# Five dense chunks moved from stage 0 to stage 2 of a five-stage graph kernel, with one buffer of table rows there

## The edit

Stage 0 keeps one chunk a turn, with `dst_sums`, `dst_operand` ahead of its second half and `dst_result` behind it. Stage 2 gets one chunk a turn. Since its `dbuf` then holds the chunk, all own rows of stage 2 go through `xdg`: the rows of group g - 1 are stored before those of group g are loaded. Own statistics come ahead of the source rows in every turn, and the loads' counts follow. `dense_relu(lambda: root(DC))` makes ScalarE take the square root for the next chunk in the middle of the product pair. The five chunks after stage 3 stay.

```diff
 SyncE, stage 0
                 dense_store()
-                next_chunk()
                 if g < G - 1:
                     x_store(0, g, xd0[g % 2])
-                dense_store()
 SyncE, stage 2
-            dense_stored()
-            x_load(2, 1, 1)
 
             for g in range(G):
                 if g > 0:
-                    x_store(2, g - 1, xd[(g - 1) % 2])
-                    if g < G - 1:
-                        x_stored()
-                        x_load(2, g + 1, (g + 1) % 2)
-            x_store(2, G - 1, xd[0])
-            boundary_store(xt[0], bx)
-            x_stored()
-            x_load(3, 0)
+                    x_store(2, g - 1, xdg)
+                    x_stored()
+                    x_load(2, g)
+                next_chunk()
+                if g == G - 1:
+                    x_store(2, g, xdg)
+                    boundary_store(xt[0], bx)
+                    x_stored()
+                    x_load(3, 0)
+                dense_store()
 TensorE, stage 0
                 if g < G - 1:
                     dense_relu()
-                    dense_lin()
                     lin_dst(sums_at(0, g), tmpA, GU)
-                    dense_relu()
 TensorE, stage 2
             for g in range(G):
+                if g > 0:
+                    sage(GU)
+                dense_lin()
+                lin(Y, g * GC, GU, W_SELF, BROW_L2)
                 if g == G - 1:
+                    boundary_sums(Y)
                     sage(GU)
-                lin(Y, g * GC, GU, W_SELF, BROW_L2)
-                if 0 < g < G - 1:
-                    sage(GU)
-            boundary_sums(Y)
-            sage(GU)
-            boundary_sage()
+                    boundary_sage()
+                dense_relu()
 ScalarE, stage 0
                 if g < G - 1:
                     root(DC)
-                    dense_relu()
-                    root(DC)
-                    dense_lin()
                     root(GC)
                     see.add("nb_a")
+                    dense_relu(lambda: root(DC))
                     for u in range(GU):
                         unit()
-                    root(DC)
-                    dense_relu()
-                    root(DC)
 ScalarE, stage 2
             for g in range(G):
-                if g == G - 1:
+                if g > 0:
                     sage(g - 1)
+                dense_lin()
+                root(DC)
+                root(GC)
                 root(GC)
                 lin(GU, at(Y, g * GC), at(Xs, g * GC), "e", n_e)
-                root(GC)
-                if 0 < g < G - 1:
-                    sage(g - 1)
-            see.add("o")
-            sage(G - 1)
-            boundary_sage()
+                if g == G - 1:
+                    see.add("o")
+                    sage(G - 1)
+                    boundary_sage()
+                dense_relu(lambda: root(DC))
 VectorE, stage 0
                 if g < G - 1:
                     chunk_norm()
                     src_sums(g)
+                    dst_sums(g)
+                    dst_operand(g)
                     chunk_scales()
                     chunk_relu()
                     chunk_first()
-                    dst_sums(g)
-                    dst_operand(g)
-                    chunk_lin()
-                    chunk_norm()
                     dst_result(g)
-                    chunk_scales()
-                    chunk_relu()
-                    chunk_first()
 VectorE, stage 2
             for g in range(G):
+                if g > 0:
+                    own_result(g - 1)
+                chunk_lin()
+                chunk_norm()
+                own_scales(g)
                 src_scales(2, g)
                 src_first(g)
-                if g == G - 1:
-                    own_result(g - 1)
-                own_scales(g)
-                if g == G - 1:
-                    own_first(g)
                 add_positive(cols(Xs, g), GU)
                 scan(Y, g, True)
-                if 0 < g < G - 1:
-                    own_result(g - 1)
-                if g < G - 1:
-                    own_first(g)
                 scale_sums(g, s_hs)
...
+                chunk_scales()
+                chunk_relu()
+                chunk_first()
```

More of the change, by code:

```diff
@@ L1088, in sage @@
                     if u + VU < GU:
-                        normed(at(tmpB), at(xd[g % 2]), n_a[g % 2], UC * (u + VU), UC).then_inc(s_h, 1)
+                        normed(at(tmpB), at(xdg), n_a[g % 2], UC * (u + VU), UC).then_inc(s_h, 1)
                     unit()
@@ L1158, in _ @@
                     unit(1)
[L1159 to L1162, removed]
                     root(DC)
@@ L1794, in _ @@
                     mark("st")
[L1795 to L1799, removed]
                     chunk_norm()
@@ L1835, in _ @@
                 chunk_relu()
-                if g < G - 1:
-                    chunk_first()
+                chunk_first()
             def own_scales(g):
-                dve.wait_ge(s_xl[g % 2], 32 * ((G if g % 2 == 0 else 0) + g // 2 + 1))
-                dst_scales(xd[g % 2], n_a[g % 2])
+                dve.wait_ge(s_xl[0], 32 * (G + g + 1))
+                dst_scales(xdg, n_a[g % 2])
+                first_units(tmpB[:, :, :], xdg, n_a[g % 2], "a")
             def own_result(g):
-                add_positive(xd[g % 2], GU)
+                add_positive(xdg, GU)
@@ L1845, in own_result @@
                 mark("xu")
-            def own_first(g):
-                first_units(tmpB[:, :, :], xd[g % 2], n_a[g % 2], "a")
             boundary_scales()
             for g in range(G):
+                if g > 0:
[3 more added lines that the diff above has]
+                own_scales(g)
                 src_scales(2, g)
                 src_first(g)
-                if g == G - 1:
-                    own_result(g - 1)
-                own_scales(g)
-                if g == G - 1:
-                    own_first(g)
@@ L1859, in _ @@
                 add_positive(cols(Xs, g), GU)
                 scan(Y, g, True)
-                if 0 < g < G - 1:
-                    own_result(g - 1)
-                if g < G - 1:
-                    own_first(g)
                 scale_sums(g, s_hs)
[L1866 to L1876, removed]
+                if g == G - 1:
+                    mark("ct")
+                    boundary_local(blocal, Y, 2)
+                    boundary_total(blocal)
+                    v.tensor_scalar(bs[:, 0, :], blocal[:, :], b_invdeg, None, ALU.mult).then_inc(s_hv, 1)
+                    see.add("hv")
+                    own_result(g)
+                    dve.wait_ge(s_xb, 32)
+                    used(v.scalar_tensor_tensor(bx, result()[0:P, 0:D], 0.0, bx, ALU.max, ALU.add))
+                    all_used()
+                    mark("xu")
+                    mark("st")
@@ L1878, in dst_next @@
+                chunk_scales()
+                chunk_relu()
+                chunk_first()
             def dst_next(g):
-                dve.wait_ge(s_xl[0], 32 * (G + 3 + g + 1))
+                dve.wait_ge(s_xl[0], 32 * (2 * G + g + 1))
                 dst_scales(xdg, n_a[0])
@@ L1886, in _ @@
             all_used()
-            dve.wait_ge(s_xs, 32 * G * 3)
-            chunk_first()
             for g in range(G):
@@ L1946, in _ @@
                 scale_sums(g, s_hs)
-                dve.wait_ge(s_xl[g % 2], 32 * ((2 * G + 3 if g % 2 == 0 else 2) + g // 2 + 1))
+                dve.wait_ge(s_xl[g % 2], 32 * ((3 * G if g % 2 == 0 else 0) + g // 2 + 1))
                 step(v.tensor_tensor(xd[g % 2][:, :, :], xd[g % 2][:, :, :], cols(Xs, g), ALU.add))
```

## The program it belongs to

```python
h = relu(LN(x)); d = rsqrt(deg + 1)                       # block 0, graph convolution
x = x + seg((h @ W0.T)[src] * (d[src] * d[dst])) + (h @ W0.T) * d * d + b0
h = relu(LN(x))                                           # block 1, edge MLP
x = x + relu(seg(h[src] + edge_attr) @ W1 + b1) @ W2 + b2
h = relu(LN(x))                                           # block 2, own rows and mean of neighbours
x = x + relu(h @ W_self + (seg(h[src]) / max(deg, 1)) @ W_neigh + b)
h = relu(LN(x))                                           # block 3, attention and two hops
x = x + concat(attention(h), two_hops(h) @ W_g + b_g) @ W_w + b_w
```

## The kernel as it stood

| | before |
|---|---|
| median of 3 runs | 2674.22 us (2667.4 to 2676.38) |
| profiled execution, its own time | 2669.49 us |
| its span | 2667.9 us |
| VectorE (DVE) busy | 1814.1 us, 68% |
| GpSimd (POOL) busy | 1542.3 us, 58% |
| TensorE (PE) busy | 1250.7 us, 47% |
| ScalarE (ACT) busy | 934.0 us, 35% |
| chain that ended last | DVE 30%, POOL 26%, PE 15%, ACT 14%, issue 12% |

### Its profile

One profiled execution on the slowest core, in us unless ns is written; L12 is line 12 of the kernel. 1 busy time (PEld: TensorE's weight loads), 2 busy tenths in 40 slices (PEclk: granted clock), 3 DMA queues, 4 the chain that ended last, 5 costly groups with the idle time before them and its releaser, 6 DMA issues.

```text
span 2667.9 us, 26791 instructions
## 1 busy us (share of the span) xinstructions
PE 1250.7 (47%) x6540; PEld 982.6 (37%) x6540; DVE 1814.1 (68%) x7318; ACT 934.0 (35%) x2617; POOL 1542.3 (58%) x1451
## 2 busy tenths in 40 slices
PE   0474554454353565561245443644552355645530
PEld 0464444343342454441235443533541234323320
DVE  4688888889867766752568635576557755799970
ACT  0375353443332333331235333633452244200100
POOL 2777767772058775007777148774003777437776
PEclk9956787887776767775678775665665576877765
DMA  4311223231135133222012221321221022101110
GB/s 96 98 26 37 54 70 89 56 90 45 47 74 132 36 75 73 70 61 58 5 45 45 59 51 32 75 56 23 70 70 38 21 68 52 38 8 39 39 40 19
DMA packets 76078, 145.31 MB, mean 54 GB/s; under 512 B 43080, under 2 KB 53243, under 8 KB 67059
## 3 DMA queue, kind: packets, MB, share of 16 engines
q1 hardware_dynamic: 30801, 118.87, 18.0%
q0 software_dynamic: 45136, 24.90, 4.4%
HBM read 106.61 MB, written 64.65 MB: 64 GB/s over the span
## 4 chain that ended last, share of the span: by engine, by line
DVE 30%; POOL 26%; PE 15%; ACT 14%; issue 12%; DMA 2%; SPq 1%; DVEq 0%; ACTq 0%; POOLq 0%
POOL Xs L581 18%; DVE Y L1636 7%; POOL out L588 7%; ACT dbuf L1038 5%; DVE st L1522 5%; PE psT L716 4%; ACT Y L1038 3%; ACT HT L1020 2%; PE psM L760 2%; DVE dbuf L1552 2%; ACT tmpB L1038 1%; DVE dbuf L1555 1%; DVE tmpA L1464 1%; PE psO L738 1%; SPq L450 1%
## 5 line engine op out<-in xcount | busy, mean ns | idle before, releaser
L581 POOL DMA_INDIRECT Xs<-xt,rep_i x600 | 667.0, 1112 | 544.6 <-DMA xt<-bx 362.7
L1020 ACT ACTIVATE HT<-psT 128x500 f32<-128x500 f32 (+1 forms) x456 | 259.9, 575 | 860.3 <-PE psT L716 859.2
L716 PE MATMUL psT<-ident,dbuf 125*128 125x125 f32 x800 | 170.0, 367 | 502.9 <-DVE dbuf L1555 256.4
L581 POOL DMA_INDIRECT Y<-gt,rep_i x200 | 208.8, 1044 | 254.3 <-DVE mcol L1262 193.7
L716 PEld LDWEIGHTS psT<-ident,dbuf 125*128 125x128 f32 x800 | 127.5, 192 | 561.8 <-ACT dbuf L1038 295.3
L1636 DVE TENSOR_TENSOR_SCAN Y<-same,Y 125x40 f32<-125x40 f32 x1600 | 302.8, 274 | 1.5
L585 POOL DMA_INDIRECT Xs<-in_x,src_i x200 | 223.2, 1116 | 60.8 <-issue 60.8
L1030 ACT ACTIVATE sm<-sm,epsc 125x32 f32<-125x32 f32 (+2 forms) x88 | 28.1, 319 | 545.4 <-DVE sm L1529 545.4
L588 POOL DMA_INDIRECT out<-xdg,sct_i x120 | 132.3, 1102 | 102.6 <-DVE mcol L1262 66.4
L1522 DVE BATCH_NORM_STATS2 st<-Xs 125x6 f32<-125x64 f32 x800 | 103.2, 210 | 115.0 <-DMA Xs<-xt,rep_i 115.0
L716 PE MATMUL psT<-ident,Y 125*128 125x125 f32 x400 | 82.0, 348 | 199.9 <-DVE Y L1555 154.3
(11 more groups left out here) (441 smaller groups left out, 3315.0 us busy)
## 6 DMA issues: line engine op xcount, KB each, us to landing
din<-in_x SPq DMA_DIRECT2D x25, 960.0 KB
out<-dbuf SPq DMA_DIRECT2D x50, 480.0 KB
xdg<-xt SPq DMA_DIRECT2D x16, 1200.0 KB
xt<-xdg SPq DMA_DIRECT2D x11, 1200.0 KB
Xs<-xt,rep_i POOLq DMA_INDIRECT x600
ea_s<-in_edge_attr SPq DMA_DIRECT2D x1, 6250.0 KB, 23.8
Y<-ea_s SPq DMA_DIRECT2D x5, 1200.0 KB
gt<-tmpA SPq DMA_DIRECT2D x5, 1200.0 KB
```

The source lines that it names most:

```text
L581: nc.gpsimd.indirect_dma_start(dst, None, table, bass.IndirectOffsetOnAxis(ap=index[:, t:t + 1], axis=0), bounds_check=highest[rows], oob_ ...
L716: last = nc.tensor.transpose(bank[:, q * P:(q + 1) * P], pairs(src, col + 2 * q), ident[0:P, 0:P])
L1020: nc.scalar.activation(HT[:, k % 2, 0:n * P], psT[k % 2][:, 0:n * P], ACT.Copy).then_inc(s_ht, 1)
```

## Forecast, written ahead of the run

It took no engine as full and a chain of hand-offs between VectorE, ScalarE and TensorE as setting a turn's length. From 2674 us, stage 0 gives 71, the gap 20, stage 2 loses 160: 2743 us, range 2705 to 2775.

## Timing with the edit

Change in run time: +2.8%.

The changed kernel takes 2744.8 us (median of 4, 2743.85 to 2750.84) against 2671.8 us (median of 4) for the kernel before on the same chip: a ratio of 1.0281 (95% interval 1.0264 to 1.0298), 73 us slower. The profiled execution took 2750.84 us with a span of 2749.1 us, at the upper end of those four.

A forecast was written before the change was run, and what follows sets the result against it.

The forecast's parts named there:

- the links of the new turn: Stage 2: statistics, products, norm, own and source rows, scan and scaling form one chain, about 102 us; four turns lose 172 us.
- the tail: Stage 2's last turn: its end shortens by about 10 us, own rows being done before it.
- the single buffer: Stage 2: store and reload of own rows fit behind the chunk norm.
- stage 0's turn: Stage 0: a turn falls from 109.3 to about 92 us, 17 to 18 less; four turns gain about 71 us.
- an unchanged last turn: Stage 0: the last turn's second chunk already lay behind the stage's end, so only four turns gain.
- the closer hand-off: Stage 0: the remaining chunk's second half runs straight behind its statistics, so VectorE waits about 10 us more a turn.
- the gap behind stage 0: Before stage 1's first row statistics: the moved chunk had delayed them about 20 us, which comes back.
- the opposite case: Chunk costs 28 us in both stages, gather waits absorb 12 in stage 2: 2596 us; chance of faster 0.05.

## Looking back

### Why the prediction of 2743 us was close, and which steps missed

**The measured outcome.** The change moves one dense chunk a turn from stage 0 to stage 2. The kernel went from 2671.8 to 2744.8 us; 2743 was forecast, with a range of 2705 to 2775. The main cause is that a stage 2 turn became one chain of hand-offs between VectorE, ScalarE and TensorE that the new order forms and the chunk lengthens: its mean went from 58.6 to 101.8 us, so that four turns grew by 172.8 us, less 10.0 in the last. In stage 0 the same five chunks gave back 79.0 us over four turns, less 11.8 in the last, and 17.1 in the gap behind. Per stage 2 turn, VectorE's own work rose by 23.2 us and its idle time other than for gathers by 32.6, while its waits for gathers, 12.6, went away. That the chain's length sets the turn, and not the sum of one engine's work, is shown by a kernel with identical work in which ScalarE takes one square root (0.32 us) after the chunk's product pair rather than in its middle: the stage 2 turn fell from 101.8 to 90.9 us with VectorE's work unchanged (61.7 and 61.3 us), and the kernel took 2708.3 us.

**Where the 43 us of a turn come from.** A kernel in the new order with no chunk in stage 2, and without the reloads of own rows between its groups (the later groups go on with the first group's rows), took 66.6 us a turn, 8 more than before. But the old turn held 12.6 us of waits for gathers, which this one does not have; taken out, 46.0 us of the old turn remain (an estimate), so the new order adds about 20.6 us to the chain and 12.6 of them were hidden. The chunk adds 35.2 us on top (101.8): 21.7 of VectorE's work and 13.4 of waits, 10.5 of which go when the square root is moved. Which part of the new order costs most was not isolated. Putting the own rows' statistics back beside the source product gave 4.3 us a turn, and the kernel took 2735.8 us.

**Right in sum: stage 2.** The prediction added the links of the new turn and said 102 us a turn, 172 us in four, 10 back in the tail; measured 101.8, 172.8 and 10.0. Its links as listed add up to 103.4. From the chunk's statistics to the last addition of its linear product it had 47.9 us (5.4 + 26 + 19 - 2.5), and 45.0 were measured; the scan was put at 11 and takes 12.7, the source product at 12.5 and takes 13.9. These misses nearly cancel. It did not name the square root that holds the product pair. It had this hold in its sum all the same, since it took the link from stage 1, where the same square root stands in the middle of the pair. With the square root moved, those 45.0 us were 34.3.

**Right: the single buffer hides, but only behind the chunk.** The prediction let store and reload fit behind the chunk norm. With the four reloads taken out the kernel took 2746.7 us and the turn was unchanged. Without a chunk in stage 2 the same round trip stands open: 17 to 18 us a turn, 84.2 against 66.6 us.

**Wrong: stage 0's turn and its limit.** The forecast was 92 us a turn, a gain of 71 us over four turns, and an unchanged last turn. The mean turn fell further, to 88.6 us (79.0 us over four). The prediction took 24 us of VectorE work out of a turn and put 6 of waits in (4 less for the chunk, 10 more for the closer hand-off). In the turns read side by side (109.3 and 88.8 us) the work fell by 20.9 us, from 92.0 to 71.1, and the waits stayed, 17.3 and 17.7 us. But the last turn grew from 65.3 to 77.1 us, because its own rows had not been gathered: VectorE waited 13.55 us for them. The prediction had left GpSimd out of stage 0. Once the first group's store is done, GpSimd needs 277 to 284 us for its remaining gathers, and the shorter turns ran into their end. With the square root put behind the product pair in stage 0, four turns took 320.0 us instead of 354.2, but the stage ended only 12 us earlier, with that wait grown to 37.34 us. The two misses, 8 us more gain and 12 us less, nearly cancel: that is luck, and the closeness of the sum owes something to it.

**Nearly right: the gap behind stage 0.** Twenty us were expected from a chunk that had delayed stage 1's first statistics; 17.1 came, and VectorE now waits 19.67 us for the gather there.

**Why the opposite case failed.** Faster, at 2596 us, needed a chunk to cost the same 28 us in both stages with gather waits absorbing 12 of them in stage 2, a turn of about 74 us. The gather waits of 12.6 us were absorbed in full. What the case left out is the new order, about 20.6 us a turn. The chunk itself cost 35.2 us, not 28: its product pair stands before the own rows' product in the programs of ScalarE and TensorE, and is itself held 20 us for statistics that VectorE makes after the scan. With that hold removed the chunk costs 24.3 us a turn (90.9 against 66.6), close to its VectorE work.

**Open.** Moving the square root of stage 2 saved 43.5 us of the stage in the profiled executions and 36.5 us between the medians. That kernel's times spread over 16 us and rank as TensorE's mean granted clocks in them (2702.9 us at 0.708, 2719.4 at 0.697); what spreads them was not tried. The two kernels without a chunk in stage 2 ran once each.

### What to carry to other kernels

Filling a stage's idle time works only where the filler stands off the chain that sets the turn. Price the order that the filler forces as well as the filler: here it cost about 20 us a turn beside the chunk's 35, and idle time before the gathers hid 12.6 of it. Add up the links from one mark round to the same mark again, along each engine's program, before trusting busy shares. Look for an instruction that waits on a later producer in the middle of a sequence others need; moving one 0.32 us square root was worth 10.9 us a turn. And when an engine gets faster, read how far the engine next in line (here the gathers behind one store) is from becoming the limit.

### What was not expected of the hardware

The segment scan of the first group in a stage, 64 scans, takes 9.1 us, that of later groups 12.7 to 13.3. The code differs in the initial value: a constant in the first group, the last column of the group before elsewhere. That it is the operand that costs was not isolated. One gather issue on GpSimd beside each of the shorter scans is long as well. The scans of groups 0 and 1 in stage 2, each with an issue of GpSimd's that falls into it, timelines of the kernel after:

```profile
1193.99 9.12 DVE L1624 TENSOR_TENSOR_SCAN Y<-same,Y 125x40 f32<-125x40 f32 x64
```
```profile
1195.70 8.28 POOL L579 DMA_INDIRECT Xs<-xt,rep_i  x1 [0.30 <-issue]
```
```profile
1293.72 12.77 DVE L1624 TENSOR_TENSOR_SCAN Y<-same,Y 125x40 f32<-125x40 f32 x64
```
```profile
1299.61 1.08 POOL L579 DMA_INDIRECT Xs<-xt,rep_i  x1 [0.30 <-issue]
```

One gather issue that otherwise shows about 1.0 us took 8.28 us, until 0.9 us after the scan's end at 1203.1; in stages 0, 1 and 3 one issue beside the first group's scan took 8.81, 8.82 and 8.42 us. In group 1's scan of 12.77 us the issues took 1.07 to 1.12 us each. The Trainium skill ("SBUF — State Buffer", SBUF: two separate sides) says that VectorE and GpSimd share a port pair as an exclusive lock, which VectorE takes for an instruction in a 2-port mode or, against a GpSimd instruction that reads SBUF, for one with two inputs in SBUF. These scans have two inputs in SBUF, and the 8.28 us would fit such a lock held over a row of them. No run isolates it, and the gathers that ran nearly freely beside the longer scans show that not every row of scans does this.
